# Turning the attention probabilities by products with the identity in a six-layer decoder kernel

**Trace summary.** The page is one execution under the profiler, slowest core; times in us unless marked ns, Lnnn a source line. Parts: engine busy times, 40 slices in busy tenths (PEclk is TensorE's granted clock), DMA queues, the critical chain, the costliest instruction groups (busy, mean ns, idle before and its releaser), DMA issues.

```text
span 637.7 us, 8681 instructions
## 1 busy us (share of the span) xinstructions
PE 494.7 (78%) x3526; PEld 308.5 (48%) x3526; DVE 398.3 (62%) x618; ACT 241.6 (38%) x362; POOL 163.4 (26%) x122
## 2 busy tenths in 40 slices
PE   7888788988899999886983655677768677698970
PEld 3666567777355554433331212133435565575850
DVE  4873756453633423798799999997967735351321
ACT  4444643333622134343452333222525553544331
POOL 2022100001000003166475757434520022021113
PEclk9796956556799999799995898888979876698976
DMA  8940000000000000005100000010010000102111
GB/s 307 417 160 1 3 1 1 2 1 2 0 1 0 1 1 0 0 2 209 54 0 1 0 0 1 0 36 0 1 35 2 2 1 30 34 17 79 38 42 45
DMA packets 12630, 24.33 MB, mean 38 GB/s; under 512 B 1168, under 2 KB 8464, under 8 KB 12048
## 3 DMA queue, kind: packets, MB, share of 16 engines
q1 hardware_dynamic: 12080, 22.74, 9.9%
q0 software_dynamic: 512, 1.05, 0.6%
HBM read 21.30 MB, written 3.93 MB: 40 GB/s over the span
## 4 chain that ended last, share of the span: by engine, by line
PE 51%; DVE 28%; issue 8%; ACT 7%; POOL 3%; DMA 3%; SPq 0%; DVEq 0%; ACTq 0%; POOLq 0%
PE banks L1013 41%; DVE KM L900 9%; PE banks L1028 7%; DVE KM L905 3%; ACT BIG L484 3%; DVE KM L886 2%; DVE MX L676 2%; DVE BIG L679 2%; DVE ST L655 1%; ACT X L502 1%; DVE BIG L876 1%; POOL RS L391 1%; DMA OH<-late_y_rows,PLACES 1%; POOL OH L457 1%; PE banks L1371 1%
## 5 line engine op out<-in xcount | busy, mean ns | idle before, releaser
L439 POOL TENSOR_TENSOR KM<-V,BIG 128x1024 f32<-128x1024 f32 x32 | 92.0, 2878 | 93.0 <-ACT V L590 92.8
L1013 PE MATMUL banks<-SPLITS,select_b 96*128 96x512 bf16 (+1 forms) x112 | 44.3, 417 | 53.7 <-DVE KM L905 25.7
L391 POOL TENSOR_TENSOR RS<-VE,minus_half 128x4 f32<-128x4 f32 x16 | 18.2, 1139 | 261.9 <-DVE VE L665 261.9
L900 DVE TENSOR_TENSOR_SCAN KM<-KM 128x1024 f32<-128x1024 f32 x32 | 80.9, 2528 | 1.3 <-POOL KM L439 1.3
L1013 PE MATMUL banks<-moe,BIG 128*128 128x128 f32 (+1 forms) x476 | 78.2, 316 | 3.0 <-DVE BIG L999 2.8
L1013 PE MATMUL banks<-KM,second 128*128 128x512 f32 x128 | 73.7, 707 | 3.2 <-DVE KM L905 3.2
L1013 PE MATMUL banks<-V,BIG 128*64 128x18 f32 (+2 forms) x1152 | 55.4, 241 | 18.9 <-ACT BIG L484 18.8
L1013 PEld LDWEIGHTS banks<-V,BIG 128*64 128x64 f32 x1152 | 52.0, 186 | 32.6 <-ACT BIG L484 29.4
L1013 PEld LDWEIGHTS banks<-moe,BIG 128*128 128x128 f32 x476 | 61.4, 201 | 12.7 <-issue 12.2
L1028 PE MATMUL banks<-second,BIG 128*128 128x128 f32 x288 | 57.2, 366 | 11.5 <-ACT BIG L480 11.5
L484 ACT COPY BIG<-banks 128x1024 f32<-128x1024 f32 x36 | 36.4, 1013 | 77.7 <-PE banks L1028 77.7
(11 more groups left out here) (174 smaller groups left out, 676.3 us busy)
## 6 DMA issues: line engine op xcount, KB each, us to landing
moe<-in_w_dram SPq DMA_DIRECT2D x8, 512.0 KB, 11.2
KM<-in_ctx_keys_dram SPq DMA_DIRECT2D x2, 1024.0 KB, 16.1
moe<-in_w2b_dram SPq DMA_DIRECT2D x4, 512.0 KB, 7.9
late_x_rows<-in_zeros_dram SPq DMA_DIRECT2D x2, 704.0 KB, 18.5
V<-in_ones_at_dram SPq DMA_DIRECT2D x2, 576.0 KB, 7.1
V<-in_ctx_values_dram SPq DMA_DIRECT2D x2, 576.0 KB, 16.2
mid<-in_mid_dram SPq DMA_DIRECT2D x1, 1128.0 KB, 8.9
V<-in_wide_values_dram SPq DMA_DIRECT2D x2, 544.0 KB, 3.6
```

Of the source, the lines that this page charges most:

```text
L391: nc.gpsimd.tensor_tensor(RS[s][:, :], VE[s][:, :], minus_half[:, :], ALU.pow).then_inc(sem["rstd_ready"][s], 1)
L439: nc.gpsimd.tensor_tensor(states(s, n), key_copies(s, n).unsqueeze(1).broadcast_to([P, 2, TOK]), XU[s], ALU.mult).then_inc(sem["drive_read ...
L900: step(nc.vector.tensor_tensor_scan(state, decays(s, n).rearrange("p c t -> p (c t)"), state, 0.0, ALU.mult, ALU.add))
L1013: return nc.tensor.matmul(out_, lhsT, rhs, start=start, stop=stop, skip_group_check=True)
```

**Old kernel.**

| | before |
|---|---|
| time, median of three runs | 637.68 us (637.18 to 639.31) |
| the profiled execution's own time | 639.62 us |
| its span in the profile | 637.7 us |
| TensorE busy, matmuls | 494.7 us, 78% |
| VectorE busy | 398.3 us, 62% |
| ScalarE busy | 241.6 us, 38% |
| GpSimd busy | 163.4 us, 26% |
| mean granted TensorE clock | 0.832 |

**Task.**

```python
def _L0_xattn_ref(x, context, w_qkv, w_proj, b_proj):      # 16 heads of 8
    ...
    attn = jnp.einsum('bhnd,bhmd->bhnm', q * scale, k).astype(jnp.float32)
    attn = jax.nn.softmax(attn, axis=-1).astype(dtype)
    out = jnp.einsum('bhnm,bhmd->bhnd', attn, v)
    ...

x = _layernorm(x + _L0_attn_ref(...))     # causal attention
x = _layernorm(x + _L0_xattn_ref(...))    # 64 own and 64 context keys
x = _layernorm(x + _L0_ffn_ref(...))      # mixture of experts
x = _layernorm(x + _L1_attn_ref(...))     # state-space layer
x = _layernorm(x + _L1_xattn_ref(...))    # attention with 8 heads of 16
x = _layernorm(x + _L1_ffn_ref(...))      # attention, then mixture of experts
```

**Modification.** One line of the turn on TensorE is exchanged. `mm(out, lhsT, rhs)` computes lhsT.T @ rhs, so with the identity as rhs it leaves the transposed block, as the transpose did. The operands, their order, the number of instructions, the semaphores and the PSUM banks stay as they are. Other transposes (L1019, L1066, L1346, L1371) stay.

```diff
@@ -1025,7 +1025,7 @@
                     pe.wait_ge(sem["probs_ready"][s], k + 1)
                     flat = W[s][:, 2 * c:2 * c + 2, :].rearrange("p a b -> p (a b)")
                     for j in range(8):
-                        i = nc.tensor.transpose(flat[:, j * P:j * P + P], probs(s, c)[:, j * P:j * P + P], ident)
+                        i = mm(flat[:, j * P:j * P + P], probs(s, c)[:, j * P:j * P + P], ident)
                     i.then_inc(sem["probsT_psum"][s], 1)
                     yield True
```

**Forecast.** The prediction took the granted TensorE clock, at half in slow stretches, as what could move. Gains of 19, about 5 and about 3 us made 27; it took 24 off 638 for 614 us, range 600 to 639.

**Outcome.** New time over old: 1.0051, so slower.

| | before | after |
|---|---|---|
| time, median of 20 runs each | 639.4 us (636.59 to 645.37) | 644.3 us (636.79 to 649.14) |
| ratio after to before | | 1.0051, 95% interval 1.0027 to 1.0075 |
| the profiled execution's own time | 639.62 us | 638.53 us |
| its span in the profile | 637.7 us | 636.7 us |
| TensorE busy, matmuls | 494.7 us, 3526 matmuls | 495.1 us, 3814 matmuls |

The kernel became 0.5% slower. The profiled execution of after is one of its quickest: the runs at a mean clock of 0.902 to 0.907 took 636.79 to 639.23 us, those at 0.881 to 0.886 took 646.51 to 649.14 us (one run doesn't fit: 643.7 us at 0.876).

The account below looks back on a forecast made before the run.

Parts of the forecast that it names:

- the exchange itself costs nothing: In the turn on TensorE: eight transposes took 1.97 us at half clock, eight plain products 1.91, so worth about nothing.
- rows 1: Trace rows before the change, same stretch at half clock: eight transposes 1.97 us, eight plain f32 products 1.91 us.
- the clock in the cross-attention can rise: In the slow stretch two turns go from 10.5 to 7.4 us, 1.55 us a turn; about twelve turns, 19 us.
- the transposes don't count for the clock: On TensorE at 120 to 130 us, clock 0.50 though busy 8.90 of 10 us; transposes, a third, are first suspect.
- The sum, stage by stage: Gains of 19 us in the slow stretch, about 5 in the last attentions, about 3 in the first; 27 together.
- The way to the other side: Nine-column products hold the clock down; each of 36 turns gets 0.06 us longer, 640 us; slower given 0.11.

**Why the prediction was wrong.**

It forecast 614 us, faster by 3.7%, and the kernel went from 639.4 to 644.3 us (ratio 1.0051, 1.0027 to 1.0075). The main cause: a plain f32 product is two TensorE instructions, a transpose one, so the turning has 576 matmuls instead of 288 and takes 2.05 us a turn instead of 1.09 at full clock. That doubled work also lifted the clock in the cross-attention from 0.53 to 0.90, where that pays for itself; in the other attentions it doesn't, and the two nearly cancel.

**That the exchange itself costs nothing: wrong, and this step decided the sign.** The prediction set eight transposes, 1.97 us, beside eight plain products, 1.91 us, at half clock in the trace before, and put the exchange at nothing. The count in a row is of instructions. Those eight came from the output projection, whose loop has four products. The same could be seen in the page before: 36 turns have 16 value products each, 576, and the row of the values says x1152. Read so, eight plain products are 16 instructions: twice the 1.91 us of rows 1 at half clock, 3.8 us, and 2.05 us at full clock, as measured in after.

**That the clock in the cross-attention can rise: right.** In 84 to 150 us, where TensorE was busy for 59.13 of 66 us before, it went from 0.53 to 0.90, and a pair of turns from 10.5 to 8.4 us where the clock held.

**That the transposes don't count for the clock: wrong.** The prediction saw a full clock elsewhere at about the same busy time and suspected the transposes of holding it down; but its own rows from the full clock had eight transposes in them, in 1.04 us at 491 us. With every block transposed twice and none turned by a plain product, the clock in that stretch was 0.91 (0.95 in the profile of the timed runs) and the kernel took 639.46 us, ratio 1.0060 (1.0012 to 1.0107), within the intervals as much as the change. With plain products of one instruction each (bf16) the clock stayed at 0.54. What the lifted runs share is 16 instructions of 128 by 128 a turn instead of eight, whatever their kind.

**The sum, stage by stage.** The cross-attention was to gain 19 us and gained 5.1 in the profiled execution: the clock gave back 0.8 us on 32 value instructions and 0.9 us on 32 score instructions, and nothing on the turning, whose doubled work took the doubled clock. The last attentions were to gain 5 us and lost 6.5: five of the ten turns between 487 and 558 us had already run at full clock, and four turns that TensorE reached after a wait ran largely at half clock even when doubled, 3.4 to 3.8 us each. The turning there rose from 15.1 to 26.3 us and the value products fell only from 14.9 to 11.2. The first was to gain 3 and lost 2.1. Runs of the two parts alone show it: plain products in the cross-attention alone measured 0.9908 (0.9859 to 0.9957), in the other three attentions alone 1.0123 (1.0046 to 1.0200).

**The way to the other side** was put down as value products holding the clock at half, with 640 us. It priced the turning 0.06 us a turn longer, though its two rows had the plain products 0.06 us shorter. The time came out near 640 us by luck, in another way: the clock rose and the extra instructions ate it.

What stays open: where the slower executions of after lose their time, since the profiled one was among its quickest; which part of the doubled work lifts the clock, since no run set the number of instructions, their length and their weight loads apart; and why the cross-attention was some 4 us shorter with repeated transposes than with plain products (86.4 against 90.4 us in the profiled executions).

**What to carry to other kernels.**

Before exchanging one TensorE operation for another, compare the counts of the trace's rows with the loops of the code: here an f32 product showed up twice (576 for 288), an f32 transpose and a bf16 product once (288 for 288). Price a change at both clocks, since the work that the rising clock paid for in the cross-attention (90.4 us instead of 95.5) was paid in full where the clock was already up: 2.05 us instead of 1.09 a turn. And don't read a half clock as a fault of the kind of instruction until a run has changed the amount and the kind apart.

**What the runs showed of the hardware that was not expected.**

Useless work made this kernel faster: transposing each block twice in the cross-attention alone, with nothing else changed, took the kernel from 637.97 to 632.69 us, ratio 0.9864 (0.9793 to 0.9935), because the granted clock there went from 0.53 to 0.90 and the neighbours on TensorE got shorter (32 value instructions 1.11 us instead of 1.89).

The lifted clock wasn't steady. In the profiled execution with plain products, single turns stretched in the midst of quick ones (2.81 to 3.53 us at 84, 94 and 104 us, instead of 2.05), and the runs of that kernel spread over 12 us, by and large the quicker the higher their mean clock (636.79 us at 0.907, 649.14 us at 0.882, but also 643.7 us at 0.876).

Reading only the upper half of each f32 probability as bf16, at a stride of two, turned the blocks in 1.03 us a turn at half clock, and the kernel took 628.79 us, ratio 0.9781 (0.9724 to 0.9838), at the price of the lower 16 bits.
